# Causal mask of a chunked scan: 32 extra contraction rows over blocks of four tokens, and the exact triangle on VectorE

## The edit

The constant weights `ident_b`, `never` and `nsel` go. The running sums `cum` get 32 more rows (96 to 127) that say in which block of four tokens a source token lies, and the moving operand `minus` holds the negated head selectors in rows 0 to 95 and the large negative number for later blocks in rows 96 to 127, four target tokens to an element. One matmul per half then does the work of two. Inside the 4x4 blocks on the diagonal the mask is not applied to the exponents: ScalarE copies tokens and pair matrix in one instruction, VectorE multiplies the pair matrix by the exact triangle `upto` into `gm`, and the mix becomes a scalar_tensor_tensor that first takes the smaller of the exponential and 1. TensorE no longer waits for `gm`. The two position tables move into `mix[0]`, `cr2` into `cr`. The list of what ScalarE and VectorE signal at the start changes to match; it is not shown.

```diff
@@ -71,9 +71,7 @@
         group_avg = sb("group_avg", [P, P])
         selbase = sb("selbase", [96, 32])
         sel = sb("sel", [96, 32], BF16)
-        ident_b = sb("ident_b", [P, P], BF16)
-        never = sb("never", [P, P], BF16)
-        nsel = sb("nsel", [96, 32], BF16)
+        minus = sb("minus", [P, 32, 32], BF16)
         small = sb("small", [P, 256])
         w_in = sb("w_in", [P, NBR, 648])
         conv_w = sb("conv_w", [P, NBR, XT, TAPS])
@@ -113,7 +109,7 @@
         th = sb("th", [P, XT, UT])
         xbc = [arena[:, i * XT * UT:(i + 1) * XT * UT].rearrange("c (t n) -> c t n", t=XT) for i in range(2, 4)]
         bt = [arena[:, 3072 + i * UT:3072 + (i + 1) * UT] for i in range(2)]
-        xtok = [sb(f"xtok{i}", [P, XT, P]) for i in range(2)]
+        xtok = [sb(f"xtok{i}", [P, XT + 1, P]) for i in range(2)]
         ebuf = sb("ebuf", [P, NH, P])
         gm = [sb(f"gm{i}", [P, P]) for i in range(2)]
         mix = [sb(f"mix{i}", [P, NH, P]) for i in range(2)]
@@ -142,9 +138,8 @@
         lna = sb("lna", [P, GC])
         ec = [sb(f"ec{i}", [P, 3, GC]) for i in range(2)]
         wd = [sb(f"wd{i}", [P, 2 * NBR, 2, NH]) for i in range(2)]
-        cum = [sb(f"cum{i}", [96, UT], BF16) for i in range(2)]
+        cum = [sb(f"cum{i}", [P, UT], BF16) for i in range(2)]
         cr = sb("cr", [96, UT])
-        cr2 = sb("cr2", [96, UT])
 
         sums = sb("sums", [P, 8])
         bnst = sb("bnst", [P, NT, 6])
@@ -510,13 +506,12 @@
                     part = cum[p][:, j * Q:(j + 1) * Q]
                     for half in range(2):
                         r = i * NH + half * 4
-                        mm(pd[:, half * 512:(half + 1) * 512], ident_b[:], never[:].unsqueeze(1).broadcast_to([P, 4, P]),
+                        mm(pd[:, half * 512:(half + 1) * 512], part,
+                           minus[:, r:r + 4, :].unsqueeze(3).broadcast_to([P, 4, 32, 4]),
                            start=True, stop=False, skip_group_check=True)
-                        mm(pd[:, half * 512:(half + 1) * 512], part, nsel[:, r:r + 4].unsqueeze(2).broadcast_to([96, 4, P]),
-                           start=False, stop=False, skip_group_check=True)
                         for h in range(4):
                             ins = mm(pd[:, half * 512 + h * Q:half * 512 + (h + 1) * Q],
-                                     sel[:, r + h:r + h + 1].broadcast_to([96, P]), part,
+                                     sel[:, r + h:r + h + 1].broadcast_to([96, P]), part[0:96, :],
                                      start=False, stop=(h == 3), skip_group_check=True)
                     ins.then_inc(decay_mm, 1)
 
@@ -524,7 +519,6 @@
 
                     pe.wait_ge(xbc_ready, HEAD + v_ + k + 1)
                     pe.wait_ge(xtok_ready, HEAD + q)
-                    pe.wait_ge(gm_ready, HEAD + q)
                     for t in range(XT):
                         nc.tensor.transpose(pt[:, t * P:(t + 1) * P], xbc[k % 2][:, t, j * Q:(j + 1) * Q], ident[:])
                     pe.wait_ge(bt_ready, HEAD + v_ + k + 1)
@@ -765,14 +759,18 @@
         @block.scalar
         def _(act):
             af = nc.scalar.activation
-            head_start(act, (rstd_ready, ln_ready, dt_exp, cum_exp, bc_copied, conv_tanh_ready, bt_ready, xtok_ready, gm_ready, ebuf_ready,
+            head_start(act, (rstd_ready, ln_ready, dt_exp, cum_exp, bc_copied, conv_tanh_ready, bt_ready, xtok_ready, ebuf_ready,
                              squared, tz_ready, yts_ready, branch_copied, proj_copied, squares_ready, k_ready,
                              q_ready, xst_ready, y5_ready, x_copied, x_tap0, bc_tap0))
             act.wait_ge(weights_in, 16 * len(loads))
             af(sel[:], selbase[:], ACT.Copy)
-            af(ident_b[:], ident[:], ACT.Copy)
-            af(never[:], after[:], ACT.Copy, scale=NEVER)
-            af(nsel[:], selbase[:], ACT.Copy, scale=-1.0).then_inc(selectors_made, 1)
+            for p in range(2):
+                for j in range(2):
+                    af(cum[p][96:P, j * Q:(j + 1) * Q].rearrange("r (s q) -> r s q", q=4),
+                       ident[96:P, 96:P].unsqueeze(2).broadcast_to([32, 32, 4]), ACT.Copy)
+            af(minus[0:96, :, :], selbase[:].unsqueeze(2).broadcast_to([96, 32, 32]), ACT.Copy, scale=-1.0)
+            af(minus[96:P, :, :], after[96:P, 96:P].unsqueeze(1).broadcast_to([32, 32, 32]), ACT.Copy,
+               scale=NEVER).then_inc(selectors_made, 1)
             af(par("A"), par("A"), ACT.Exp).then_inc(a_step, 1)
 
             def step_sizes(q):
@@ -844,9 +842,8 @@
                     act.wait_ge((xd0_ready, xd1_ready)[j], HEAD + n)
                     act.wait_ge(dx_ready, HEAD + m - 1)
                     act.wait_ge(state_mm, HEAD + m - 1)
-                    af(xtok[j][:], pt[:, 0:XT * P].rearrange("c (t n) -> c t n", t=XT), ACT.Copy).then_inc(xtok_ready, 1)
-                    act.wait_ge(mix_ready, HEAD + m - 1)
-                    af(gm[j][:], pt[:, XT * P:(XT + 1) * P], ACT.Copy).then_inc(gm_ready, 1)
+                    act.wait_ge(gm_ready, HEAD + m - 1)
+                    af(xtok[j][:].rearrange("c t n -> c (t n)"), pt[:], ACT.Copy).then_inc(xtok_ready, 1)
 
                 def decay_exp(m, q):
                     act.wait_ge(decay_mm, HEAD + q + 1)
@@ -1076,20 +1073,20 @@
                 src = px[0:96, 2 * UT:3 * UT]
                 if r == 0:
                     dve.wait_ge(cum_mm, HEAD + q + 1)
-                    v.tensor_copy(cum[p][:], src).then_inc(part_step, 1)
+                    v.tensor_copy(cum[p][0:96, :], src).then_inc(part_step, 1)
                 elif r == 1:
                     dve.wait_ge(part_step, q * 5 + 1)
-                    v.tensor_tensor(cr[:], src, cum[p][:], ALU.subtract).then_inc(part_step, 1)
+                    v.tensor_tensor(cr[:], src, cum[p][0:96, :], ALU.subtract).then_inc(part_step, 1)
                 elif r == 2:
                     dve.wait_ge(part_step, q * 5 + 2)
                     v.tensor_copy(cum[p][32:64, :], cr[32:64, :]).then_inc(part_step, 1)
                     v.tensor_copy(cum[p][64:96, :], cr[64:96, :]).then_inc(part_step, 1)
                 elif r == 3:
                     dve.wait_ge(part_step, q * 5 + 4)
-                    v.tensor_tensor(cr2[64:96, :], cr[64:96, :], cum[p][64:96, :], ALU.subtract).then_inc(part_step, 1)
+                    v.tensor_tensor(cr[64:96, :], cr[64:96, :], cum[p][64:96, :], ALU.subtract).then_inc(part_step, 1)
                 else:
                     dve.wait_ge(part_step, q * 5 + 5)
-                    v.tensor_copy(cum[p][64:96, :], cr2[64:96, :]).then_inc(cum_ready, 1)
+                    v.tensor_copy(cum[p][64:96, :], cr[64:96, :]).then_inc(cum_ready, 1)
 
             def convolve(k, i, b, xn, r, t):
 
@@ -1150,11 +1147,13 @@
 
                     def mix_pairs(j, m, q):
 
+                        dve.wait_ge(xtok_ready, HEAD + q + 1)
+                        v.tensor_tensor(gm[j][:], xtok[j][:, XT, :], upto[:], ALU.mult).then_inc(gm_ready, 1)
                         dve.wait_ge(ebuf_ready, HEAD + q + 1)
-                        dve.wait_ge(gm_ready, HEAD + q + 1)
+                        dve.wait_ge(gm_ready, HEAD + m + 1)
                         dve.wait_ge(y_mm, HEAD + m - 1)
-                        v.tensor_tensor(mix[j][:], ebuf[:], gm[j][:].unsqueeze(1)
-                                            .broadcast_to([P, NH, P]), ALU.mult).then_inc(mix_ready, 1)
+                        v.scalar_tensor_tensor(mix[j][:], ebuf[:], 1.0, gm[j][:].unsqueeze(1).broadcast_to([P, NH, P]),
+                                               ALU.min, ALU.mult).then_inc(mix_ready, 1)
 
                     def update_state(i, j, m):
                         dve.wait_ge(state_mm, HEAD + m + 1)
```

More of the change, by code:

```diff
@@ L85, in hybrid_kernel @@
         expert_b = sb("expert_b", [NE, P])
-        pos_t = sb("pos_t", [P, HW])
-        pos_w = sb("pos_w", [P, P])
         pos = sb("pos", [P, 2, HW])
@@ L161, in hybrid_kernel @@
         dump = tz[:].rearrange("c j d -> c (j d)")
+        pos_w, pos_t = mix[0][:, 0, :], mix[0][:, 1, 0:HW]
         gates = ebuf[:].rearrange("c a (s e) -> c (a s) e", e=NE).rearrange("c (q s) e -> c q s e", q=4)
@@ L250, in hybrid_kernel @@
             (ident[:], a["c_ident"]), (upto[:], a["c_upto"]), (after[:], a["c_after"]),
-            (group_avg[:], a["c_group"]), (selbase[:], a["c_sel"]), (pos_t[:], a["c_pos"]),
+            (group_avg[:], a["c_group"]), (selbase[:], a["c_sel"]), (pos_t, a["c_pos"]),
             (small[:, 0:col], a["small"]), (w_in[:], a["w_in"].rearrange("i c n -> c i n")),
@@ L255, in hybrid_kernel @@
             (wqkv[:, 0, :], a["wq"]), (wqkv[:, 1, :], a["wk"]), (wqkv[:, 2, :], a["wv"]),
-            (router[:], a["router"]), (expert_b[:], a["expert_b"]), (pos_w[:], a["pos_w"]), (local_w[:], a["local_w"]),
+            (router[:], a["router"]), (expert_b[:], a["expert_b"]), (pos_w, a["pos_w"]), (local_w[:], a["local_w"]),
```

(2 more changed lines are left out.)

## What the kernel has to compute

```python
xBC = silu(causal_conv4(u @ Wi[:, 256:640]))         # xh (256), Bm (64), Cm (64)
dt = softplus(u @ Wi[:, 640:648] + dtb)
dA = exp(dt * -exp(Alog))
def step(h, inp):                                      # lax.scan over the tokens
    dA_t, dt_t, x_t, B_t, C_t = inp
    h = dA_t[:, :, None, None] * h + (dt_t[:, :, None] * x_t)[..., None] * B_t[:, None, None, :]
    y = einsum('bhdn,bn->bhd', h, C_t)
    return h, y
y = (ys + Dp * xh) * silu(u @ Wi[:, :256])
return (y * rsqrt(mean(y * y) + 1e-5) * nw) @ Wo
```

## Where the time went without the edit

| | before |
|---|---|
| time, median of 3 runs | 12062.81 us (12048.22 to 12113.42) |
| profiled execution, span | 12258.1 us |
| PE busy | 11276.0 us (92%) |
| PEld (weight loads) busy | 7704.4 us (63%) |
| DVE busy | 8834.7 us (72%) |
| ACT busy | 6331.7 us (52%) |
| POOL busy | 5964.3 us (49%) |

### Profiler output for the unedited kernel

How to read it: one execution, slowest core, us unless ns; L and a number is a source line. 1 busy time by engine, 2 the same in 40 slices (tenths; PEclk the granted TensorE clock), 3 DMA queues, 4 the chain that set the end, 5 groups by cost and what they waited for, 6 DMA issues and landing times.

```text
span 12258.1 us, 213526 instructions
## 1 busy us (share of the span) xinstructions
PE 11276.0 (92%) x56300; PEld 7704.4 (63%) x56300; DVE 8834.7 (72%) x15487; ACT 6331.7 (52%) x15566; POOL 5964.3 (49%) x7122
## 2 busy tenths in 40 slices
PE   8999799997999979999799997999979999799997
PEld 5776367663676736776366673667736676366763
DVE  6777577775777757777577785777757777578775
ACT  4555455553555535555355553555535555355553
POOL 5555155551555515555155552555515555155552
PEclk8888888888888888888888788888888888888888
DMA  0000000000000000000000000000000000000000
GB/s 19 2 2 2 18 4 2 2 2 19 4 2 2 2 19 4 2 2 2 19 4 2 2 2 20 3 2 2 2 19 3 2 2 2 20 3 2 2 2 21
DMA packets 35744, 71.54 MB, mean 6 GB/s; under 512 B 4312, under 2 KB 24544, under 8 KB 33248
## 3 DMA queue, kind: packets, MB, share of 16 engines
q1 hardware_dynamic: 34400, 55.83, 1.4%
HBM read 39.04 MB, written 16.78 MB: 5 GB/s over the span
## 4 chain that ended last, share of the span: by engine, by line
PE 74%; issue 14%; DVE 8%; ACT 2%; DVEq 1%; POOL 0%; ACTq 0%; SPq 0%; DMA 0%; POOLq 0%
PE py L588 13%; PE px L489 7%; PE pz L597 6%; PE px L579 6%; PE pz L558 5%; PE py L590 5%; PE pd L513 4%; PE pd L515 4%; PE pd L518 4%; PE pt L531 3%; PE pt L529 3%; PE px L471 2%; PE pd L735 2%; PE px L735 2%; PE pyt L550 2%
## 5 line engine op out<-in xcount | busy, mean ns | idle before, releaser
L1103 DVE SCALAR_TENSOR_TENSOR arena<-pre,conv_w,arena 128x256 f32<-128x256 f32 x4752 | 2585.2, 584 | 67.4 <-ACT arena L802 35.7
L588 PEld LDWEIGHTS py<-xd,mix 128*128 128x128 f32 x16384 | 2156.8, 211 | 301.2 <-issue 213.0
L588 PE MATMUL py<-xd,mix 128*128 128x32 f32 x16384 | 2229.1, 293 | 32.9 <-DVE xd L1145 32.8
L349 POOL TENSOR_TENSOR y<-y,zg 128x256 f32<-128x256 f32 x1024 | 859.4, 839 | 2228.5 <-DVE zg L1214 2175.2
L1156 DVE TENSOR_TENSOR mix<-ebuf,gm 128x1024 f32<-128x1024 f32 x1024 | 1441.7, 1408 | 358.4 <-ACT ebuf L854 191.4
L390 POOL TENSOR_TENSOR arena<-state,ec 128x256 f32<-128x256 f32 x1024 | 708.8, 692 | 1529.8 <-DVE state L1162 1529.6
L489 PE MATMUL px<-ust,w_in 128*128 128x256 f32 x3216 | 1190.3, 492 | 22.2 <-DVE cum L1092 22.2
L518 PEld LDWEIGHTS pd<-cum,sel 96*128 96x128 bf16 x8256 | 742.5, 111 | 708.0 <-issue 381.1
L367 POOL TENSOR_TENSOR dx<-xtok,small 128x256 f32<-128x256 f32 x1024 | 1084.6, 1059 | 109.8 <-ACT xtok L847 109.8
L1162 DVE TENSOR_TENSOR state<-arena,px 64x256 f32<-64x256 f32 x1024 | 434.9, 425 | 954.1 <-PE px L579 934.4
L345 POOL TENSOR_TENSOR y<-y,dx 128x256 f32<-128x256 f32 x1024 | 1097.4, 1072 | 2.9 <-DVE y L1175 2.9
(11 more groups left out here) (228 smaller groups left out, 21696.9 us busy)
## 6 DMA issues: line engine op xcount, KB each, us to landing
arena<-in_x SPq DMA_DIRECT2D x9, 2048.0 KB, 7.7
zg<-in_x SPq DMA_DIRECT2D x64, 256.0 KB, 2.8
out<-br SPq DMA_DIRECT2D x128, 128.0 KB, 1.7
w_in<-in_w_in SPq DMA_DIRECT2D x1, 1296.0 KB
w_out<-in_w_out SPq DMA_DIRECT2D x4, 128.0 KB
expert_w<-in_expert_w SPq DMA_DIRECT2D x1, 512.0 KB
proj_w<-in_proj_w SPq DMA_DIRECT2D x1, 320.0 KB
small<-in_small SPq DMA_DIRECT2D x1, 72.0 KB
```

The costliest lines, as they stand in the source:

```text
L588: mm(py[:, h * HD:(h + 1) * HD], mix[j][:, h, :], xd[j][:, 0, h * HD:(h + 1) * HD], start=True, stop=True, skip_group_check=True)
L1103: ins = v.scalar_tensor_tensor(o, pre[k % 2][:, t, r:r + UT], conv_w[:, i, t, r:r + 1], o, ALU.mult, ALU.add)
```

## Expected

The prediction took TensorE to set the pace in the scan: 490 us gained there less 150 us put back for VectorE gives 340 us, from 12063 to about 11720 us, with a range of 11470 to 11960 us.

## On the chip

Run time went up by 1.3%.

The changed kernel takes 12231 us (median of 4 runs, 12191 to 12277) against 12062 us: a ratio of 1.0133, 95% interval 1.0101 to 1.0165. It is slower by 1.3%, where 2.8% faster was forecast.

The account below looks back on a forecast made before the run.

Parts of the forecast that it names:

- TensorE's gain: In the scan, removing the 2064 L513 matmuls, two per chunk, takes off their 4% of the chain, some 490 us.
- the overlap on VectorE: Added VectorE work, about 510 us, falls partly into idle time before the mix and other instructions; 150 us counts.
- the triangle multiply: On VectorE, a 128x128 multiply per chunk: 180 ns as a share of 1435 ns, with its start say 0.3 us.
- the slower mix: On VectorE, the mix in scalar_tensor_tensor form goes from 1435 ns to maybe 1.6 or 1.7 us.
- The 510 us: VectorE's added multiply and slower mix together, some 0.5 us per chunk over 1024 chunks, on an engine busy 72%.
- The 150 us: Part of VectorE's added work that counts, on the chain's DVE stretches and where the step sizes' polynomial fills VectorE.
- this rival: VectorE, some 80% of a shorter unit, paces the scan; outputs wait, lower clock lasts longer: about 12180 us; slower has 0.07.

## Looking back

### Why the prediction was wrong

**What is right: TensorE's gain.** I forecast 490 us for the 2064 removed matmuls, from their share of the chain of waits. With the merged matmul alone, and the rest as before, the kernel took 11679 us beside 12284 us for the kernel before: 605 us less. The granted clock was higher too (0.848 to 0.855 against 0.828 to 0.833), so the 605 us are not the time of these matmuls alone.

**The step that failed: the overlap on VectorE.** I put the triangle multiply at 0.3 us per chunk and the slower mix at 0.2 us, together 510 us, let most of it fall into VectorE's idle time, and counted 150 us, a figure for which I had no working. The 510 us were near: VectorE's busy time rose by 476 us between the two profiles. That is in part luck, as the multiply took 583 us where I had some 300, and the mix grew by 96 us where I had some 200. The 150 us were wrong: once TensorE's matmuls were gone, the multiply counted in full. The main cause of the measured outcome is the 128x128 multiply. Without it the changed kernel took 11664 us; with it, and the two-input mix, 12215 us in the same comparison. These 551 us are nearly all of TensorE's 605. The changed kernel itself took 12231 and 12269 us in two other comparisons.

**How long the multiply is.** Alone it takes 0.28 us, as I had it; but 517 of the 1024 took 0.85 us on average. Each of these began while a GpSimd operation was running and ended 0.14 to 0.15 us behind its end: for example 0.66 us beside one of 0.63 us, and 1.13 us beside one of 1.17 us. The Trainium skill, SBUF — State Buffer, section "SBUF: two separate sides", says that a VectorE operation with two SBUF inputs and a GpSimd operation that reads SBUF take turns for one pair of ports, for the whole instruction. These records agree with it. The Trainium skill, VectorE: DVE Perf Modes, in its section on the TRN2 errata, gives (N+151)/0.96 ns for an fp32 tensor_tensor add, from which an estimate for 128 columns is 291 ns. The short half of the records (0.28 us) agrees, and the formula holds nothing of GpSimd. Yet the time does not follow this length alone: in a second profile of the changed kernel the multiplies took 480 us instead of 583, at the same span (12191 and 12189 us).

**Why it counted.** VectorE was idle for 3423 us of the profiled span before (12258 less 8835). I read this as slack. There was room for one half of the change, but not for both. With VectorE's half alone and all the old matmuls the kernel took 12207 us beside 12284 us, so nothing came on top, and the idle time (span less busy time) fell to 2877 us. With the merged matmul alone it fell as far, to 2844 us, since the span became shorter and VectorE's work did not. After that the multiply found no room: the idle time is 2779 us in the changed kernel without the multiply and 2878 us with it, while VectorE's busy time rises by 492 us (8819 to 9311) and the span by 591 us (11598 to 12189). So the 2064 matmuls, worth 605 us without the multiply, are worth nothing with it (12207 us with them, 12215 and 12231 us without). That the idle time which stays is waiting in a loop of the two engines, and in the stages behind the scan, is my reading; it was not tried.

**The place adds to it.** The multiply stands in front of mix and xd, for which TensorE waits: 343 us idle ahead of the output matmuls, 186 us without the multiply. With the two multiplies of a unit moved to where VectorE waits for a state update (their product is not used) the kernel took 11916 us, beside 12269 us for the changed kernel on the same chip. VectorE's busy time was nearly the same (9214 and 9269 us), so busy time alone does not set the time: these 353 us are more than half of what the multiply cost, and they go with its place.

**The clock.** With the multiply the same 54236 matmuls keep TensorE busy for 10856 us at a granted clock of 0.829, without it for 10443 us at 0.860. So 413 of the 591 us are seen on TensorE as the same work, more of it at the lower level (1.2 instead of 2.4 GHz), and 178 us as more idle time (1333 less 1155). Which of the two comes first was not separated. The prediction named this rival: VectorE as pacemaker, the outputs waiting, a longer stretch at the lower clock, and 12180 us. Its signs came, and 12231 us; the prediction gave "slower" a chance of 0.07.

**The mix.** I feared 0.2 us for the scalar_tensor_tensor form. The form costs nothing that these runs show: with the two-input form the mix took 1500 ns instead of 1501, and the kernel 12215 us.

**What stays open.** The kernel before took 12062, 12150 and 12284 us in three comparisons, the changed one 12231 and 12269 us. The granted clock went with it, 0.828 to 0.833 at 12284 us and 0.837 to 0.843 at 12150 us. What sets that level was not tried. Against 12284 us the changed kernel, never run beside it, would not have been slower; the two comparisons in which both ran say 0.9% and 1.3% slower. So the multiply explains why the gain is gone; why the change came out slower rather than level stays open.

### What to carry to other kernels

An engine's idle share (28% here) is no measure of the room for more work. Either half of this change fitted in without loss, and both together did not: of 3423 us of VectorE's idle time 2700 to 2920 us stayed in every profile of an edited kernel. So a move of work from the busiest engine to the next one is to be priced with the first engine already shorter. A small VectorE operation with two SBUF inputs is to be priced by records of such operations beside a busy GpSimd (0.47 and 0.57 us on average in two profiles here, 0.28 us alone), and by what waits behind it. Try each half of such a move alone: here the half that removes was worth 605 us, and one instruction of the other half cost 551 us.

### What the runs showed of the hardware that was not expected

A kernel with more work on VectorE came out 0.6% faster: with the old mask matmuls and the multiply, 12207 us beside 12284 us for the kernel before (ratio 0.9935, 0.9911 to 0.9960), with 11077 us of TensorE time for the same 56300 matmuls that had taken 11276 us in the profile before. The granted clock was 0.843 to 0.853, against 0.828 to 0.833 in the runs beside it. The same edit gives ScalarE one copy in place of two and TensorE one wait less; which part raised the clock was not tried.

With TensorE's matmuls the loading of instructions shrank. With the old matmuls (here with the multiply) the page shows:

```profile
q8 instruction: 574, 9.40, 0.3%
...
L511 PE MATMUL pd<-never,ident_b 128*128 128x512 bf16 x2064 | 926.1, 449 | 76.1 <-issue 76.1
```

and in the changed kernel:

```profile
q8 instruction: 142, 2.33, 0.1%
...
L509 PE MATMUL pd<-minus,cum 128*128 128x512 bf16 x2064 | 935.9, 453 | 0.0
```

These are 9.40 MB of instructions against 2.33 MB, and 76 us of TensorE idle on issue at the first matmul of the exponents against none. The page before has 9.40 MB and 80.5 us, and all six profiles with the merged matmul have 2.33 MB and none. That the one comes from the other was not tried; if it does, these 76 to 80 us are part of the 605 us.
